# A decoder layer with routed experts: the shared network moved into the cross-attention steps, and the block tables built by a scan and turned on TensorE

**Profiler page.** How to read it: one execution, slowest core, us unless ns; L and a number is a source line. 1 busy time by engine, 2 the same in 40 slices (tenths; PEclk the granted TensorE clock), 3 DMA queues, 4 the chain that set the end, 5 groups by cost and what they waited for, 6 DMA issues and landing times.

```text
span 847.6 us, 19554 instructions
## 1 busy us (share of the span) xinstructions
PE 713.8 (84%) x4625; PEld 484.0 (57%) x4626; DVE 521.6 (62%) x1723; ACT 248.3 (29%) x519; POOL 412.8 (49%) x540
## 2 busy tenths in 40 slices
PE   6946868678778778789979999999999999997585
PEld 3524545435565556635446666666666666665374
DVE  5534777668778877564226666666666666665265
ACT  1213444235454444220102222222222222222012
POOL 2300555412776777675305555555555555555200
PEclk9985888579888988699989999999999999999798
DMA  8961111000222223436428989999999999986485
GB/s 278 308 211 26 27 25 24 10 15 15 86 86 80 87 85 110 154 130 220 166 78 187 206 186 205 205 206 204 207 207 204 205 208 206 205 202 119 93 262 167
DMA packets 101813, 125.13 MB, mean 148 GB/s; under 512 B 14865, under 2 KB 80897, under 8 KB 101634
## 3 DMA queue, kind: packets, MB, share of 16 engines
q1 hardware_dynamic: 56162, 68.58, 24.5%
q0 software_dynamic: 25152, 35.14, 23.1%
q10 hardware_dynamic: 20448, 20.77, 9.4%
HBM read 71.60 MB, written 50.74 MB: 144 GB/s over the span
## 4 chain that ended last, share of the span: by engine, by line
PE 45%; POOL 15%; SPq 13%; issue 11%; DVE 9%; DMA 3%; DVEq 2%; ACT 1%; ACTq 0%; POOLq 0%
PE ps L877 16%; PE ps L896 12%; POOL rows_d L467 7%; PE ps L887 5%; POOL ltmp L105 4%; SPq L318 4%; PE ps L867 3%; POOL lrs L106 3%; SPq L364 3%; PE ps L932 3%; SPq L329 2%; SPq L365 2%; DVEq L1217 1%; PE ps L743 1%; PE ps L754 1%
## 5 line engine op out<-in xcount | busy, mean ns | idle before, releaser
L489 POOL DMA_INDIRECT acc_d<-reg_q,toks x132 | 205.1, 1554 | 165.6 <-DVE reg_q L1250 153.4
L877 PE MATMUL ps<-wring,reg_q 128*128 x528 | 181.7, 467 | 1.2 <-DVE reg_q L1220 1.2
L896 PE MATMUL ps<-wring,reg_q 88*128 x528 | 136.6, 380 | 0.6 <-ACT reg_q L607 0.6
L896 PEld LDWEIGHTS ps<-wring,reg_q 88*128 88x128 f32 x528 | 99.4, 191 | 38.0 <-issue 7.8
L467 POOL DMA_INDIRECT rows_d<-x_sb,slot x96 | 93.7, 976 | 38.0 <-issue 25.0
L877 PEld LDWEIGHTS ps<-wring,reg_q 128*128 128x128 f32 x528 | 91.6, 194 | 30.2 <-issue 2.9
L1220 DVE COPY reg_q<-ps 128x256 f32<-128x256 f32 x132 | 56.0, 425 | 62.8 <-PE ps L867 60.1
L607 ACT ACTIVATE reg_q<-ps 88x256 f32<-88x256 f32 x132 | 50.2, 380 | 151.6 <-PE ps L887 103.1
L1250 DVE TENSOR_SCALAR reg_q<-ps,wcol 128x256 f32<-128x256 f32 x132 | 63.8, 483 | 30.9 <-PE ps L896 29.7
L611 ACT ACTIVATE reg_q<-ps 128x176 f32<-128x176 f32 x132 | 41.9, 318 | 123.6 <-PE ps L877 123.6
L1230 DVE TENSOR_TENSOR reg_q<-reg_q,ps 128x176 f32<-128x176 f32 x132 | 44.6, 338 | 41.9 <-ACT reg_q L611 41.5
(11 more groups left out here) (182 smaller groups left out, 1092.6 us busy)
## 6 DMA issues: line engine op xcount, KB each, us to landing
wring<-in_wgu SPq DMA_DIRECT2D x64, 352.0 KB
reg_q<-rows_d ACTq DMA_DIRECT2D x134, 136.0 KB
wring<-in_wdn SPq DMA_DIRECT2D x64, 176.0 KB
acc_d<-pad SPq DMA_DIRECT2D x68, 128.0 KB
wring<-acc_d SPq DMA_DIRECT2D x16, 512.0 KB, 4.6
rows_d<-pad SPq DMA_DIRECT2D x33, 136.0 KB
rows_d<-pad POOLq DMA_DIRECT2D x32, 136.0 KB, 2.1
acc_d<-reg_q,toks POOLq DMA_INDIRECT x132, 4.7
```

What stands on the lines that cost most here:

```text
L489: g.indirect_dma_start(out=acc_d[:, :], out_offset=bass.IndirectOffsetOnAxis(ap=toks[:, q:q + 1], axis=0), in_=y_sb[:, q, :], in_offset=No ...
L877: last = mm(ps[:, 2 + r, 0:2 * F], xgT[:, r, c * P:(c + 1) * P], wring[:, bass.ds(w_slot * W_SLOT + c * 2 * F, 2 * F)], start=(c == 0), st ...
L896: last = mm(ps[:, 6 + r, 0:D], actT[0:FH, r, c * P:(c + 1) * P], wring[0:FH, bass.ds(slots[0] * W_SLOT + WGU + c * D, D)], start=(c == 0), ...
```

**Starting point.**

| what | value |
|---|---|
| time, median of 3 (lowest to highest) | 850.04 us (847.9 to 854.09) |
| the profiled execution: its own time, its span | 849.2 us, 847.6 us |
| busy: PE, weight loads, DVE, ACT, POOL | 713.8, 484.0, 521.6, 248.3, 412.8 us |
| mean granted clock of TensorE, of full speed | 0.908 |
| chain that ended last, by engine | PE 45%, POOL 15%, SP queue 13%, issue 11%, DVE 9% |
| scatter of the routed rows (L467) | 96 indirect DMAs, mean 976 ns |

**Computes.**

```python
# x: 2048 tokens of 256 (32 sequences of 64); F = 176, NE = 64 experts, TOP_K = 6, shared network of width 352
x = layernorm(x + self_attention(x))          # 16 heads of 16, alibi bias, 30*tanh(s/30), causal
x = layernorm(x + cross_attention(x, ctx))    # 32 query heads of 8 on 8 key/value heads, q = x, k = v = ctx
x = layernorm(x + moe(x))
def moe(x):
    scores = softmax(x @ gate_w.T)
    topk_w, topk_ids = top_k(scores, TOP_K)
    topk_w = topk_w / (sum(topk_w) + EPS)
    comb = zeros(T, NE).at[rows, topk_ids].add(topk_w)
    gu = einsum('th,efh->tef', x, w_gate_up)
    routed = einsum('tef,ehf->th', silu(gu[..., :F]) * gu[..., F:] * comb[:, :, None], w_down)
    sgu = x @ ws_gate_up.T
    shared = (silu(sgu[..., :352]) * sgu[..., 352:]) @ ws_down.T
    return routed + shared
```

**Change tried.** Three of the four groups of the shared network move into the cross-attention steps 6 to 17, one part of a group in each step (three parts of the first layer, then the second layer), through score banks 2 and 3; the last group stays behind the stage. The order of the work in a cross-attention step is changed on TensorE, VectorE and ScalarE, and the routing of a tile comes a step later. The padding no longer goes behind the counted rows: four DMAs of ScalarE's queue fill the first 128 rows of every region during self-attention, ahead of the scatter, and an expert's last block is moved up so that it ends with its last counted row; rows that it shares with the block before get weight zero. The tables are built with a scan, for both halves of the blocks at once, and are turned by one-column matmuls straight into the row that the engines read, without DRAM. The first 22 of the groups of blocks that were looped over are unrolled. The core of the diff:

```diff
         block = stack.enter_context(nc.Block())
@@ -274,13 +276,16 @@
         def groups(eng, last, step):
             sure = T * TOPK // P // XS - 1
-            assert sure % 2 == 1
-            with eng.Fori(0, sure // 2) as pair:
-                for h in range(2):
-                    step(pair * 2 + (1 + h))
+            for n in range(1, sure):
+                step(n)
             with eng.Fori(sure, NB // XS - 1) as n:
                 with eng.If_lt(eng.to_reg(n), last):
                     step(n)
+        def shared_at(i):
+            n, f = divmod(i - GROUP - 2, GROUP)
+            return (n, f) if 0 <= n < GM else (-1, -1)
...
@@ -359,17 +364,8 @@
             sp.wait_ge(xs_mm, KC * NT)
             for e in range(WS):
                 weights(e, e)
-            sp.wait_ge(tb_off, 1)
-            with sp.Fori(0, NE // 2) as e:
-                at_row = sp.value_load(offi[0:1, bass.ds(e, 1)], min_val=0, max_val=PAD_ROW)
-                sp.dma_start(rows_d[bass.ds(at_row, P), :], pad[:]).then_inc(pads, 16)
-            sp.wait_ge(tb_row, 2)
-            sp.dma_start(tabi_d, tcoli).then_inc(tb_d, 16)
-            sp.dma_start(tab_d, tcol).then_inc(tb_d, 16)
-            sp.wait_ge(tb_d, 32)
-            sp.dma_start(tab, tabi_d.rearrange("(o a) n -> o (a n)", o=1)).then_inc(tb_in, 16)
-            sp.dma_start(ebc, tab_d[0:2, :].rearrange("(o a) n -> o (a n)", o=1).to_broadcast([P, 2 * P])).then_inc(tb_in, 16)
+            sp.wait_ge(tb_end, 1)
             for e in range(WS - 1):
                 sp.wait_ge(w_in[e], 32)
...
@@ -463,6 +459,8 @@
                     pool.wait_ge(slot_in, j + 1)
                     pool.wait_ge(row_in, j + 1)
                     pool.wait_ge(x2_done, j + 1)
+                    if j == 0:
+                        pool.wait_ge(pads, 16 * N_PADS)
                     for k in range(TOPK):
                         g.indirect_dma_start(
                             out=rows_d[:, :],
@@ -473,13 +471,6 @@
                 step(i)
-            pool.wait_ge(tb_off, 1)
-            with pool.Fori(NE // 2, NE) as e:
-                at_row = pool.value_load(offi[0:1, bass.ds(e, 1)], min_val=0, max_val=PAD_ROW)
-                pool.dma_start(rows_d[bass.ds(at_row, P), :], pad[:]).then_inc(pool_pads, 16)
-            pool.wait_ge(pads, 16 * N_PADS)
...
-            tiles(sc, self_step, 1, 1)
+            pad_at = rows_d[0:NE * REGION, :].rearrange("(e r) d -> r e d", r=REGION)[0:P]
+            def pad_rows(part):
+                e = slice(part * (NE // 4), (part + 1) * (NE // 4))
+                sc.dma_start(pad_at[:, e, :], pad[:].unsqueeze(1).to_broadcast([P, NE // 4, ROW])).then_inc(pads, 16)
+            sc.wait_ge(dinit, 3)
+            for i in range(-1, NT + 1):
+                self_step(i, i % 2)
+                if i in (1, 4, 7, 10):
+                    pad_rows(i // 3)
...
             def cross_step(i, r):
-                if there(i, 2):
-                    j = i + 2
-                    sc.wait_ge(x1_t, j + 1)
-                    if not (isinstance(i, int) and i < 0):
-                        sc.wait_ge(xs_mm, j * KC - KC)
-                    a.activation(x1T[:, r, :, :].rearrange("p c t -> p (c t)"), x1T_ps(i), ACT.Copy).then_inc(x1_ev, 1)
+                n, f = shared_at(i)
+                if 0 <= f < 3:
+                    m = SFC[f][1]
+                    sc.wait_ge(sg_mm, n * 3 + (f + 1))
+                    wait(sc, sh_in, n * 3 + f)
+                    a.activation(sgate_m[0:m, :], ps[0:m, 2, :], ACT.Silu).then_inc(sg_act, 1)
+                if there(i, -2):
+                    j = i - 2
+                    sc.wait_ge(x2_t, j + 1)
+                    a.activation(x2T[:, :, j * P:(j + 1) * P], xT_ps.rearrange("p (c t) -> p c t", c=KC),
+                                 ACT.Copy).then_inc(x2T_in, 1)
...
-            def shared_silu(n):
-                for f in range(3):
-                    m = SFC[f][1]
-                    sc.wait_ge(sg_mm, n * 3 + (f + 1))
-                    wait(sc, sh_in, n * 3 + (f - 2))
-                    a.activation(sgate[0:m, f, :], ps[0:m, SBANK[f], :], ACT.Silu).then_inc(sg_act, 1)
...
-            sc.wait_ge(tb_in, 32)
+            sc.wait_ge(xv_mm, KC * NT)
+            for f in range(3):
+                m = SFC[f][1]
+                sc.wait_ge(sg_mm, GM * 3 + (f + 1))
+                a.activation(sgate[0:m, f, :], ps[0:m, SBANK[f], :], ACT.Silu).then_inc(sg_act, 1)
+            sc.wait_ge(tb_in, 2)
             sc.wait_ge(scat, 16 * TOPK * NT)
             sc.wait_ge(pads, 16 * N_PADS)
-            sc.wait_ge(pool_pads, 16 * (NE // 2))
             sc.wait_ge(sc_mm, NT)
...
+                wait(pe, xs_sub, (i - 1) * KC + c + 1 if i else 0)
+                if c == 1:
+                    n, f = shared_at(i - 1)
+                    if 0 <= f < 3:
+                        pe.wait_ge(sh_in, n * 3 + f + 1)
+                    elif f == 3:
+                        pe.wait_ge(sd_ev, n * 2 + 2)
...
-            def shared_up(n, f):
+            def shared_up(n, f, bank):
                 f0, m = SFC[f]
-                wait(pe, sh_in, n * 3 + (f - 2))
                 for u in range(2):
                     for k in range(KC):
-                        last = mm(ps[0:m, SBANK[f] + u, :], wsgu_sb[:, k, u * SF + f0:u * SF + f0 + m],
-                                  x2T[:, k, bass.ds(n * N512, N512)], start=(k == 0), stop=(k == KC - 1))
+                        last = mm(ps[0:m, bank + u, :], wsgu_sb[:, k, u * SF + f0:u * SF + f0 + m],
+                                  x2T[:, k, n * N512:(n + 1) * N512], start=(k == 0), stop=(k == KC - 1))
                 last.then_inc(sg_mm, 1)
+            def shared_down(n, u, bank, hidden):
+                for j in range(2 * u, 2 * u + 2):
+                    for f in range(3):
+                        m = SFC[f][1]
+                        last = mm(ps[:, bank, (j % 2) * D:(j % 2 + 1) * D], hidden[0:m, f, j * P:(j + 1) * P], wsd_sb[0:m, f, :],
+                                  start=(f == 0), stop=(f == 2))
+                last.then_inc(sd_mm, 1)
+            def shared_part(i):
+                n, f = shared_at(i)
+                if n < 0:
+                    return
+                pe.wait_ge(xs_sub, min((i + 1) * KC, KC * NT))
+                if f < 3:
+                    pe.wait_ge(x2T_in, (n + 1) * GROUP)
+                    wait(pe, sh_in, n * 3 + f)
+                    wait(pe, sd_ev, n * 2)
+                    shared_up(n, f, 2)
+                else:
+                    pe.wait_ge(sh_in, n * 3 + 3)
+                    for u in range(2):
+                        shared_down(n, u, 2 + u, shid_m)
             def cross_step(i, r):
+                shared_part(i)
+                if there(i, -2):
+                    j = i - 2
+                    pe.wait_ge(x2_done, j + 1)
+                    if there(i, -3):
+                        pe.wait_ge(rk_free, j)
+                    else:
+                        pe.wait_ge(x1_ev, i + 2)
+                    for c in range(KC):
+                        last = pe.transpose(xT_ps[:, c * P:(c + 1) * P], x_sb[:, j, c * P:(c + 1) * P], ident[:])
+                    last.then_inc(x2_t, 1)
+                if there(i):
+                    turn(i, r, 0)
+                if there(i, -2):
+                    j = i - 2
+                    pe.wait_ge(x2T_in, j + 1)
+                    for c in range(KC):
+                        last = mm(lg_ps, x2T[:, c, j * P:(j + 1) * P], gw_sb[:, c, :], start=(c == 0), stop=(c == KC - 1))
+                    last.then_inc(lg_mm, 1)
                 if there(i, 1):
-                    scores(i + 1, 1 - r, 0)
+                    scores(i + 1, 1 - r, 1)
+                if there(i):
+                    values(i, r, 0)
...
                 if there(i):
-                    turn(i, r, 0)
+                    turn(i, r, 1)
+                if there(i, 2):
+                    scores(i + 2, r, 0)
+                if i == NT + 1:
+                    shared_up(GM, 0, SBANK[0])
...
-                if there(i, 1):
-                    scores(i + 1, 1 - r, 1)
-                if isinstance(i, int) and i == NT:
-                    pe.wait_ge(x2T_in, GROUP)
-                    pe.wait_ge(xs_sub, KC * NT)
-                    shared_up(0, 0)
-                if there(i):
-                    values(i, r, 0)
-                if there(i, -1):
...
-                if isinstance(i, int) and i == NT:
-                    shared_up(0, 1)
...
-            shared_up(0, 2)
-            shared_step(0, 0)
-            shared_step(1, 1)
+            pe.wait_ge(sd_ev, GM * 2)
+            for f in range(1, 3):
+                shared_up(GM, f, SBANK[f])
             pe.wait_ge(tb_cols, 1)
-            pe.wait_ge(sd_ev, 2 * GROUP)
-            pe.transpose(ps[0:8, 4, 0:P], cols[:, 0:8], ident[:]).then_inc(tb_t, 1)
-            pe.wait_ge(tb_row, 2)
-            shared_step(2, 0)
```

(240 more changed lines are left out.)

112 lines of the change are left out of this document (14 added, 98 removed).

**Outcome.** The kernel now needs 4.0% less time.

The changed kernel took 816.83 us, median of 4 runs (813.29 to 817.96), beside 850.37 us for the kernel before, a ratio of 0.9595 with a 95% interval of 0.9548 to 0.9642. The profiled execution's span is 814.1 us where it was 847.6.

A forecast was written before the change was run, and what follows sets the result against it. The prediction took TensorE to replace GpSimd as the limit of the cross-attention steps and to go on limiting the blocks. Its sum was 850 - 42 + 20 + 2, or 830 us, with a range of 806 to 848.

The forecast's parts named there:

- the tail behind cross-attention: From the last cross-attention statistics to the first expert block: 76 us before, estimated at 34 us after, 42 us saved.
- the shared network in the steps: Cross-attention steps: three shared groups raise a step from 11.3 to 13.3 us in ten full steps, 20 us given back.
- the padding in self-attention: Self-attention stage: the padding moved there may delay it by 2 us.
- the blocks: Expert blocks: limited by TensorE and expected to stay as they are, unrolled or not; no term in the sum.
- the chain of the padding and the DRAM trip: Behind cross-attention: the 76 us run through SyncE's padding stores, last at 422.9 us, and the tables' trip through DRAM.
- its sum of what is left: Behind cross-attention: norm, routing and two scatter rounds need some 24 us; tables, last shared group and first rows make 34 us.
- TensorE take over as the limit: Cross-attention steps: 4 us more TensorE work on average, 12 to 12.5 us in all, so TensorE replaces GpSimd as limit.

**Why the prediction came out right, and which of its terms were off.**

The forecast was 830 us, from 850 less 42 in the tail behind cross-attention, plus 20 for the shared network in the steps, plus 2 for the padding in self-attention. The time was 816.83 us, inside the range of 806 to 848. The tail was sized well. The other two terms were off by 24 us one way and 12 us the other, and the blocks, for which nothing had been put, gave 4 us. That the time came within 13 us of the forecast is in part luck, for half of the one miss was made up by the other.

**The main cause: the tail behind cross-attention, from the last tile's statistics to the first gate matmul of a block, fell from 77.6 us to 38.0 us.** It held two chains side by side, and the change takes both out. On SyncE and GpSimd ran the 64 padding stores, the last of SyncE's at 422.9 us, and then the tables' trip through DRAM; on TensorE ran the shared network, whose last matmul began at 431.7 us. With the three groups put back behind the stage and all else as changed, the tail took 81.0 us and the kernel 852.16 us, no better than the 851.42 us of the kernel before beside it. With the shared network in the steps and the padding loops put back in the tail, the tail took 84.3 us, some 7.6 of them because the loops began that much later behind the last statistics, and the kernel 863.86 us (one execution of each). So neither the moved network nor the moved padding shortens the tail alone; with both, 39.6 us are gone. The forecast told its 42 us along the chain of the padding and the DRAM trip and did not price the other chain by itself, but its sum of what is left was near: 34 us, for 36.2 by its own mark, the first block's first matmul (404.5 us).

**The term that was furthest off: the shared network in the steps, 20 us given back.** The forecast had TensorE take over as the limit, at 13.3 us in each of the ten full steps that hold parts of the shared network. The first half of that is right: in these ten steps TensorE was busy 111.0 us of 117.2. But a step took 11.72 us, hardly more than the 11.57 before. The forecast's 13.3 us were 8.5 us of TensorE's other work, 4 us for a part and 0.8 us for the other engines; what it came to was 7.1, 4.0 and 0.6 us. So the other work was sized too high: its 8.5 us came from one stretch of 25 us that held 254 matmuls, where the ten steps held 228 on average, and that ran at a granted clock of 0.93, below the one that the parts brought (1.00).

With the groups put behind the stage the same ten steps kept TensorE busy 90.1 us at a mean granted clock of 0.81, a mix of the 1.2 and 2.4 GHz levels; with the parts among them the clock was 1.00, and what was not shared network took 111.0 - 28.8 - 10.9 = 71.3 us. By the clock alone it would be 90.1 x 0.81 = 73 us, an estimate from these rows. So the parts brought 39.7 us of matmuls, and the rest became 18.8 us shorter. TensorE's remaining time, 112.2 - 90.1 = 22.1 us without the parts, shrank by 15.9 us to 6.2. That leaves 39.7 - 18.8 - 15.9 = 5.0 us, the price of the parts in this stretch.

The Trainium skill, in "TensorE: Matmul & The Clock Gate", section "What's actually happening", says that the clock's default state is throttled and that activity releases it. The traces agree: with the parts in these steps the mean granted clock was 1.00, without them 0.81. Two other kernels with the parts, which differ in the padding alone, show 1.00 there too.

GpSimd's pace explains why there was room. Without parts a step took 11.22 us, one normalization and six scatters of GpSimd in a row, which is where the chain of waits runs there. The new order of the steps, apart from the parts, saved 9.5 us on the 16 tiles (159.3 us from first to last statistics instead of 168.8), 6.0 of them in the five steps ahead of the parts, which the forecast had not counted; which of the reordered waits saved them was not tried.

**The term that was too small: 2 us for the padding in self-attention, where the stage up to the first score maximum grew by 14.1 us.** Of these, 2.6 us pass before the first query tile is issued (at 60.9 us instead of 58.3), ahead of any padding DMA, the first of which was issued at 82.0 us. Another 12.3 us are the query tiles: SyncE's queue issues eight DMAs of 16 KB for each, at 0.59 us as a rule, so 4.7 us in a step that took about 5.5 us before. Four DMAs of 2,176 KB of padding on ScalarE's queue slowed this issuing: the 128 issues took 91.6 us in sum instead of 79.5, and span 99.9 us instead of 87.6. Landings took up to 7.1 us instead of 3.1, and TensorE waited at the next scores. From the first scores to the last its granted clock fell from 0.77 to 0.64, but SyncE waited for TensorE no longer than before (3.1 us, 3.0 before), so the queue and not the lower clock set the pace. With the same bytes in sixteen pieces the kernel took 804.98 us, 5.3% below the kernel before instead of 4.1%, so about 1.3% of 850 us, or 11 us, went to the bunching. Issued together behind the last query tile, the padding left the scores alone (the last ran at 151.3 us instead of 165.8) but held ScalarE for 16.3 us, and the kernel took 812.64 us.

The Trainium skill, in "DMA: Bandwidth & Descriptors", section "Issuing engines are not separate DMA queues", says that DMAs of all engines run on the same 16 DMA engines and interleave, and that the time to initiate one is usually small relative to the DMA itself. The longer landings beside the padding agree with the first half. The second does not hold for the query tiles, where an issue took 0.59 us and the landing 1.8 us, and eight issues fill most of a step.

**The blocks**, for which no gain was forecast, took 350.9 us instead of 355.2 from the start of the first gate matmul to that of the last. They took 350.6 us with the groups behind the stage, so this does not come from the moved network; but with the padding loops put back the same blocks took 353.0 us, so 2 to 3 us can also come from elsewhere. Whether the gain is the unrolling was not tried.

**What to carry to other kernels.**

Where two chains run side by side in a gap, price each alone: here moving either away bought nothing until the other went too. Before adding matmuls to a stretch, look at the granted clock there. In this kernel, where it was 0.8 and another engine set the pace, most of the added work was paid for by the clock and by idle time, so the existing work should have been taken at the full clock in the sum. And a transfer that fits into free bandwidth can still hurt a queue whose issues have little slack: here the same bytes in sixteen pieces instead of four took away most of the delay.

**What was not expected of the hardware.**

Four DMAs of 2,176 KB, issued by ScalarE one right after the other, held it for 16.3 us, while the same four issued some 20 us apart took 0.38 to 0.45 us each. And SyncE's issues of 16 KB DMAs, 0.59 us as a rule, took a median of 1.17 us and up to 1.55 us while one of ScalarE's padding DMAs was under way, and their landings a median of 4.2 us instead of 1.8. These are the nine that ran between 102.5 and 111 us in the changed kernel:

```profile
L334 SPq DMA_DIRECT2D reg_q<-reg_qk x9: 592/1170/1547, 102.3 to 110.7; - x9
...
DMA to landing us min/median/max: 2.3/4.2/6.6
```

So here a large DMA of one queue slowed not only the other queue's transfers but the issuing of them.
